# Pair products on 8 by 8 patches, two at a time, in place of 4 by 8 patches, four at a time

**Profile.** One profiled execution on the slowest core, in us unless ns is written; L12 is line 12 of the kernel. 1 busy time (PEld: TensorE's weight loads), 2 busy tenths in 40 slices (PEclk: granted clock), 3 DMA queues, 4 the chain that ended last, 5 costly groups with the idle time before them and its releaser, 6 DMA issues. The chain is left out here.

```text
span 207.0 us, 7305 instructions; the slowest of 8 cores (201.1 to 207.0 us)
## 1 busy us (share of the span) xinstructions
PE 134.3 (65%) x3362; PEld 102.7 (50%) x3362; DVE 150.0 (72%) x157; ACT 67.1 (32%) x144; POOL 24.2 (12%) x82
## 2 busy tenths in 40 slices
PE   0000396959389989966765782202999999519980
PEld 0000396949389967955755782202488733203320
DVE  0186629865319882099999999999999999999100
ACT  2000003422505790699575300000033330404233
POOL 4177888000000000000000000000000000000000
PEclk9999999978969995799699985555599999985997
DMA  6699999999964560487786000000000000041346
GB/s 173 189 345 339 333 321 324 289 316 329 274 230 134 164 230 16 134 257 196 250 270 241 3 19 3 0 0 13 3 3 3 16 3 0 6 203 46 160 203 203
DMA packets 8399, 32.29 MB, mean 156 GB/s; under 512 B 1648, under 2 KB 2544, under 8 KB 7472
## 3 DMA queue, kind: packets, MB, share of 16 engines
q1 hardware_dynamic: 5776, 19.56, 28.9%
q10 hardware_dynamic: 2592, 12.26, 18.3%
HBM read 27.29 MB, written 4.19 MB: 152 GB/s over the span
## 5 line engine op out<-in xcount | busy, mean ns | idle before, releaser
L417 PE MATMUL conv_ps<-blur_mat,low 128*64 128x104 f32 (+6 forms) x680 | 36.0, 268 | 4.6 <-issue 4.6
L417 PEld LDWEIGHTS conv_ps<-blur_mat,low 128*64 128x64 f32 (+1 forms) x680 | 32.7, 162 | 8.2 <-issue 6.2
L431 PE MATMUL pair_ps<-high 128*32 128x98 f32 x1024 | 27.8, 267 | 6.0 <-issue 5.0
L652 DVE SCALAR_TENSOR_TENSOR own<-conv_ps,own_r,own 128x512 f32<-128x512 f32 (+1 forms) x17 | 12.2, 725 | 26.4 <-PE conv_ps L417 26.3
L431 PEld LDWEIGHTS pair_ps<-high 128*32 128x32 f32 x1024 | 25.2, 119 | 7.4 <-issue 6.1
L710 DVE TENSOR_TENSOR along<-low 128x2048 f32<-128x2048 f32 x12 | 27.5, 2291 | 0.7
L728 DVE TENSOR_TENSOR low<-along 128x2048 f32<-128x2048 f32 x12 | 27.4, 2285 | 0.0
L554 ACT ACTIVATE high<-high,neg_shift 128x1024 f32<-128x1024 f32 x16 | 19.0, 1188 | 7.7 <-DMA high<-in_groups_x 7.5
L431 PE MATMUL pair_ps<-low,high 128*32 128x98 f32 x512 | 13.5, 252 | 8.1 <-issue 6.0
L431 PEld LDWEIGHTS pair_ps<-low,high 128*32 128x32 f32 x512 | 11.6, 109 | 9.2 <-issue 6.6
L438 PE MATMUL small_ps<-own_mv,cst 128*128 128x1 f32 x2 | 0.6, 347 | 23.0 <-DVE own_mv L634 23.0
(11 more groups left out here) (169 smaller groups left out, 240.7 us busy)
## 6 DMA issues: line engine op xcount, KB each, us to landing
high<-in_groups_x ACTq DMA_DIRECT2D x12, 665.0 KB, 5.6
low<-in_own_c SPq DMA_DIRECT2D x8, 640.0 KB, 22.2
low<-in_groups_x ACTq DMA_DIRECT2D x6, 665.0 KB, 6.6
own<-in_own_t SPq DMA_DIRECT2D x3, 1024.0 KB, 13.3
out<-own SPq DMA_DIRECT2D x3, 1024.0 KB, 3.9
high<-in_groups_x SPq DMA_DIRECT2D x4, 665.0 KB, 25.3
low<-in_groups_x SPq DMA_DIRECT2D x2, 665.0 KB, 19.8
own<-in_own_t SPq DMA_DIRECT2D x1, 1088.0 KB, 7.1
```

Of the source, the lines that this page charges most:

```text
L417: mm = nc.tensor.matmul(dst[mine, first:outs, a - top:b - top], blur_in[0:rows, t + ahead, r, mine], mat, start=(ahead == 0), stop=(ahead ...
L431: mm = nc.tensor.matmul(dst[mine], packed[g % PACKS][:, n * PATCH:(n + 1) * PATCH], region[g % TILES][:, r:r + NR, c:c + NC], start=(turn ...
L652: stt(mine, mixed, own_r[:], mine, ALU.mult, ALU.add).then_inc(blurred, 1)
```

**Old kernel.**

| what | us |
|---|---|
| median of 3 runs | 209.86 (209.04 to 211.7) |
| the profiled execution's own time | 208.84 |
| its span on the slowest core (core 3) | 207.0 |
| spans of the 8 cores | 201.1 to 207.0 |
| VectorE busy | 150.0 (72%) |
| TensorE busy, matmul | 134.3 (65%), 3362 instructions |
| TensorE weight loads (overlap the matmuls) | 102.7 (50%) |
| ScalarE busy | 67.1 (32%) |
| GpSimd busy | 24.2 (12%) |
| pair products, matmul busy (1536 instructions, two lists of the page) | 27.8 + 13.5 |

**Computes.**

```python
def reference(x, kernel, w1, b1, w2, b2):
    # _gn: group norm, 32 groups of 8 channels each; no scale or shift
    # blur: depthwise 4x4 convolution, wrap-padded, the same taps for every channel
    x = x + blur(_gn(x), kernel)
    y = _gn(x)
    gap = mean(y, axis=(2, 3))                       # (batch, channel)
    score = relu(relu(gap @ w1.T + b1) @ w2.T + b2)  # one number per channel
    q_s = clip(floor(score), 0, 5)
    q_b = q_s + 1
    pools = [maxpool_same(y, k) for k in (1, 3, 5, 7, 9, 11, 13)]
    frac_b, frac_s = score - q_s, q_b - score
    return x + frac_b * pools[q_b] + frac_s * pools[q_s] + y
```

**Patch.** A patch becomes 8 by 8 pixels in place of 4 by 8, so a group has 16 patches in place of 32, the patch takes 64 columns of the array in place of 32, and two patches run beside each other in place of four. The neighbourhood grows from 7 by 14 = 98 to 11 by 14 = 154 pixels, and with it the sums that ScalarE copies, the weights that GpSimd sets up and the number of weighting products, which still run on four quarters (`SPLITS`). The scratch area for dynamic DMA descriptors is set to 4096 bytes.

```diff
 RR, RC = 32, 32
 TR, TC = RR + LAG, RC + 2 * LAG
-PR, PC = 4, 8
+PR, PC = 8, 8
 PATCH = PR * PC
 ARRAYS = P // PATCH
 ROW_PATCHES = RR // PR
@@
 GROUP_PAD = 32
+SPLITS = P // GROUP_PAD
@@
             for n in range(NEAR):
-                turn, array = divmod(n, ARRAYS)
+                turn, array = divmod(n, SPLITS)
                 mm = nc.tensor.matmul(pair_ps[0][array * GROUP_PAD:(array + 1) * GROUP_PAD, 0:3], pairs[:, :, n], flat_pairs[:, :, n],
-                                      start=(turn == 0), stop=(n + ARRAYS >= NEAR))
+                                      start=(turn == 0), stop=(n + SPLITS >= NEAR))
@@
-    nc = bacc.Bacc("TRN2", target_bir_lowering=False, num_devices=CORES)
+    nc = bacc.Bacc("TRN2", target_bir_lowering=False, num_devices=CORES, dynamic_dma_scratch_size=4096)
```

**Effect.** The kernel now needs 3.1% less time.

The changed kernel takes 203.9 us (203.1 to 204.0, 4 runs) where the kernel before took 210.8 us on the same chip: a ratio of 0.969 (95% interval 0.961 to 0.978), faster by 3%. Measured twice more on other chips, the same program gave 206.9 us and 0.981 (0.978 to 0.985), and 204.3 us and 0.977 (0.971 to 0.983). The forecast was 215.2 us. Some executions of any of these kernels are a few per cent longer, with one die at a lower clock; the ratios leave them out, the medians in us and some of the profiles do not.

A forecast was written before the change was run, and what follows sets the result against it. The prediction took TensorE to pace the kernel until the last blur tile and VectorE behind it: 209.9 us plus 5.0 for the later blur end plus 0.3 of stall gave 215.2 us, range 211.5 to 219.5.

The forecast's parts named there:

- TensorE paces the kernel until the last blur add, and VectorE behind it: From about 58 us TensorE paces; after the blur VectorE works without a hole, so delaying its last blur add delays the end.
- The array time of a group: Pair products on TensorE: 1.57 times the columns, 0.8 us more per group at full clock, 1.2 to 1.3 at the lower.
- The 1.37 us taken for the start of its 64 instructions: Within a group: starts within 1.37 us, against 1.31 us for 784 columns, were taken to show the four quarters overlap.
- Six groups add 5.7 us behind the hole: Between TensorE's 57.7 us hole and VectorE's last waits: four groups at 0.8 us, two at 1.25; 0.7 us taken back.
- The one hole that I used: TensorE's 3.9 us wait at 57.7 us was to absorb the added time of groups 1 to 3 ahead of it.
- The weighting and the score: Behind the blur: weighting goes from 196 to 308 instructions, about 3 us more, against 2.8 us TensorE had waited for VectorE.
- The stall of 0.3 us: Behind the blur, where longer weighting and TensorE's wait for VectorE meet: 0.3 us added to the time.
- The way out that I named: Between 58 and 88 us TensorE's waits are for transferred tiles and absorb the added time: 210.5 us; chance 0.30 within 2%.

**Why the prediction was wrong.**

**The main cause.** The change gained because TensorE has fewer instructions to load in the blur stage, which ends with VectorE's last blur add. TensorE's code comes in blocks of 256 instructions. In the kernel before it stood idle for 8.8 us between 30 us and that add (median of the cores), 7.2 us of that ahead of blocks, which in most cases began 1.2 to 1.8 us after their code had landed. After the change it is idle for 3.7 us, 2.1 us of that ahead of blocks, and the last blur add comes 4.9 us earlier, at 81.3 in place of 86.2 us. The time behind it is the same, 118.8 and 118.4 us. With the changed kernel's products of the 11 groups of this stage cut in two, which gives back the instructions and leaves columns and halves alone, the idle time was 7.4 us, 5.8 us of it ahead of blocks, and the ratio to the kernel before 1.005 (1.000 to 1.010); its doubled weight loads made a group only 0.14 us longer; with the later 13 groups cut in place of them the ratio was 0.980 (0.968 to 0.991). So halves without fewer instructions gain nothing.

**What paid for the columns.** From its first to its last product a group takes 2.06 us in place of 1.35 us at the full clock, about 7 us more for the ten groups of the stage, and yet TensorE's busy time grew from 47.2 to 47.9 us only. It had been at 1.2 GHz for 11.9 us of the stage, which cost half of that time, about 6 us; after the change it was there for 0.0 us (median; 3.4 to 6.8 us on three cores). That does not come from the holes alone: with the 11 groups cut in two the holes were back and the time at 1.2 GHz was 3.4 us.

**TensorE paces the kernel until the last blur add, and VectorE behind it: right.** All of the gain lies ahead of that add.

**The array time of a group: right.** 0.8 us more was forecast from 1232 against 784 columns; a group alone went from 1.59 to 2.35 us at the full clock. (The 1.37 us taken for the start of its 64 instructions is the length of its weight loads; its products start within 1.35 us.)

**"Six groups add 5.7 us behind the hole": this is the step that failed.** I took TensorE's holes and its clock as they stood in the trace and added columns to them. Neither stayed: the full clock gave back what the columns cost, so that TensorE is busy for 47.9 us in the stage against 47.2 us, and its idle time went from 8.8 to 3.7 us, which is the gain. The page of the profile said "issue" for 17.3 us of TensorE's waits, which means that the profile shows nothing that ended them, and listed an instruction queue; the prediction uses neither what ended the holes nor at which instruction they stood. The one hole that I used, 3.9 us ahead of 57.74 us (four groups lie ahead of it and not three, the first at 35.8 us), I read as a fixed wait that absorbs the work before it; it was a wait for code, and the one in its place was 2.4 us after the change.

**The weighting and the score: right in sign, 308 instructions where 196 were.** From the first to the last they went from 5.3 to 7.4 us, 2.1 us more where 3 was forecast, and TensorE still waited 2.5 us for VectorE, against 2.8 us before. The stall of 0.3 us did not come in that run; on a chip that granted a clock of 0.81 it was 1.8 us on core 4.

**The way out that I named, that holes absorb the added time and 210.5 us result: half of it.** Holes did absorb it, but they were holes for code and not for tiles that transfers bring, and they gave more than was put in.

**What stays open.** That code and not the number of products makes the holes rests on their place, 256 instructions apart in every run, and on their end, in most cases 1.2 to 1.8 us behind the landing of a code load. A run that added 710 waits that were long met, and no product, slowed TensorE by about 70 ns for each and went to 255.7 us, so its time tells nothing; but on two cores TensorE stopped for 1.17 and 0.46 us at such a place, counted with the added waits. Why the clock stayed up after the change is open. With pair products on halves, cut in two or not, TensorE was at 1.2 GHz for 0 to 3.4 us of the stage, and on quarters for 8.5 to 12 us (medians), but halves also mean more columns for a group, 1232 in place of 784. The kernel before with half of the patches left out took 202.9 us, a ratio of 0.958 (0.941 to 0.975); its idle time in the stage was 9.4 us and its busy time 38.4 us, so half of the columns made its gain, and it does not clear the quarters. The smaller scratch area alone took 211.0 us where before took 212.9 us with overlapping spreads and the same last blur add (86.5 us); a small effect elsewhere isn't excluded.

**What to carry to other kernels.**

Count instructions as well as columns: where TensorE's packed products are short, 256 of its instructions (64 float32 products, which stand in the trace as 128 products and 128 weight loads) can run out in less time than the next block of code needs, here 3 to 4 us, and 6.5 to 8.3 us while transfers are heavy. If a profile shows TensorE waiting for "issue" at a fixed distance in instructions, larger tiles can gain although they do more work in the array, here 2 to 3% of the time, with the added columns paid for by a clock that stayed up. Before adding work to a stage, ask what ends its idle time, as idle time that the same change removes pays for it.

**What the runs showed of the hardware.**

- Code loads came one at a time. In the trace of before, on core 3, the load of the next block began 1.0 to 1.4 us behind the start of seven blocks that had waited (57.7, 76.8, 110.2, 114.0, 117.9, 121.7 and 125.4 us) and 2.4 to 4.1 us behind four others (43.9, 93.2, 99.6 and 105.0 us). A load moved for 0.9 us or more, and a block that waited for it started 1.2 to 1.8 us after it had landed.
- Besides its two levels the clock has a state of 0.81. It was seen on no core in the first profiles of before and after, and on six of eight cores from 89 us on in one profile of the changed kernel, which took 206.9 us where 203.9 us was measured on another chip. The Trainium skill, "TensorE: Matmul & The Clock Gate", describes a limiter that takes a whole die to 13/16 of the clock once three of its cores run dense products. By its number, 0.8125, the trace agrees; by its reach it does not, as cores 2 and 3 of that profile never left the full clock for 0.81 while cores 0 and 1 of the same die were there for 31 us.
- A wait for a semaphore that was long reached made a group of TensorE's products about 70 ns longer: (6.5 - 2.1) us over 64 of them. Two such waits in a row start 106 ns apart (median, core 2).
- The 64 product instructions of a group on quarters of the array start within 1.31 to 1.35 us at the full clock, 21 ns apart, as long as their code is there.
